# Two streams of 64 gathered rows, mixed by 64-row products, and shorter lags in a recommendation tower

**Trace summary.** The page is one execution under the profiler, slowest core; times in us unless marked ns, Lnnn a source line. Parts: engine busy times, 40 slices in busy tenths (PEclk is TensorE's granted clock), DMA queues, the critical chain, the costliest instruction groups (busy, mean ns, idle before and its releaser), DMA issues.

```text
span 181.6 us, 5111 instructions
## 1 busy us (share of the span) xinstructions
PE 156.6 (86%) x1888; PEld 120.1 (66%) x1888; DVE 118.1 (65%) x300; ACT 98.0 (54%) x413; POOL 101.0 (56%) x108
## 2 busy tenths in 40 slices
PE   0288979799796887999999989999998999789894
PEld 0275865468584665656899864779986658585573
DVE  2818645588796599249874996696499669860300
ACT  3005634568674648157947675486677643623052
POOL 1777777777777777777777777777770000000000
PEclk9999999999997897599999999999999999999999
DMA  3531716341111111111111111111010000000000
GB/s 95 187 86 30 289 52 219 125 144 27 31 28 26 32 24 29 25 31 30 24 33 25 31 29 25 29 22 28 23 29 7 0 0 5 0 0 4 0 0 0
DMA packets 5295, 8.27 MB, mean 46 GB/s; under 512 B 2400, under 2 KB 3100, under 8 KB 5021
## 3 DMA queue, kind: packets, MB, share of 16 engines
q0 software_dynamic: 3328, 3.41, 8.2%
q1 hardware_dynamic: 1949, 4.62, 7.6%
HBM read 8.03 MB, written 0.00 MB: 44 GB/s over the span
## 4 chain that ended last, share of the span: by engine, by line
PE 36%; POOL 23%; DVE 16%; issue 14%; ACT 7%; DMA 2%; DVEq 0%; ACTq 0%; SPq 0%
POOL emb L313 23%; PE ps_p L432 11%; PE ps_y L397 7%; PE ps_p L450 5%; DVE z L897 4%; PE ps_u L386 3%; DVE y_var L879 3%; ACT u_sq L628 2%; DVE y L872 2%; PE ps_z L410 2%; PE ps_u L476 2%; PE ps_y L492 1%; DVE rows L889 1%; DMA emb<-tbl,idx 1%; DMA idx_base<-base 1%
## 5 line engine op out<-in xcount | busy, mean ns | idle before, releaser
L313 POOL DMA_INDIRECT emb<-tbl,idx x104 | 100.8, 969 | 35.0 <-issue 31.4
L397 PE MATMUL ps_y<-wsi,u_norm 128*128 128x192 f32 (+4 forms) x256 | 47.3, 332 | 0.0
L397 PEld LDWEIGHTS ps_y<-wsi,u_norm 128*128 128x128 f32 x256 | 41.9, 206 | 5.2 <-issue 2.1
L872 DVE SCALAR_TENSOR_TENSOR y<-ps_y,vec,shift 128x512 f32<-128x512 f32 x32 | 23.9, 746 | 22.0 <-PE ps_y L397 22.0
L628 ACT ACTIVATE u_sq<-ps_u 128x128 f32<-128x128 f32 x104 | 27.3, 279 | 11.8 <-PE ps_u L386 11.7
L621 ACT COPY emb_t<-ps_u 128x256 f32<-128x256 f32 (+1 forms) x32 | 10.5, 328 | 32.8 <-PE ps_u L376 32.7
L642 ACT ACTIVATE y_sq<-y 128x512 f32<-128x512 f32 x32 | 20.0, 624 | 9.1 <-DVE y L872 9.1
L386 PE MATMUL ps_u<-ws_c,emb_t 64*128 64x128 f32 x208 | 23.8, 337 | 0.9 <-ACT emb_t L621 0.5
L386 PEld LDWEIGHTS ps_u<-ws_c,emb_t 64*128 64x128 f32 x208 | 17.1, 214 | 9.6 <-issue 5.6
L879 DVE TENSOR_REDUCE y_var<-y_sq 128x16 f32<-128x512 f32 x32 | 21.7, 678 | 0.8 <-ACT y_sq L642 0.8
L432 PE MATMUL ps_p<-wl,z_t 128*128 128x512 f32 x40 | 21.7, 656 | 0.4 <-ACT z_t L675 0.4
(11 more groups left out here) (87 smaller groups left out, 168.3 us busy)
## 6 DMA issues: line engine op xcount, KB each, us to landing
emb<-tbl,idx POOLq DMA_INDIRECT x104, 2.4
wl<-wl_chunks SPq DMA_DIRECT2D x1, 1280.0 KB, 5.4
w_top<-w SPq DMA_DIRECT2D x1, 1280.0 KB, 5.7
dense<-dense_t SPq DMA_DIRECT2D x1, 512.0 KB, 3.8
w_top<-w SPq DMA_DIRECT2D x1, 512.0 KB
pick<-picks SPq DMA_DIRECT2D x1, 255.0 KB, 2.8
wsi_raw<-wsi_rows SPq DMA_DIRECT2D x1, 208.0 KB, 2.5
wd<-wd_t SPq DMA_DIRECT2D x1, 128.0 KB, 2.7
```

Of the source, the lines that this page charges most:

```text
L313: pool.indirect_dma_start(emb[:, k, :], None, tbl, bass.IndirectOffsetOnAxis(ap=idx[:, g:g + 1], axis=0),).then_inc(gathered[q], 16)
L397: mm = nc.tensor.matmul(flat[:, lo:hi], u_norm[:, tile, :], wsi[:, tt, b0:b1, :], start=(n == 0), stop=(n == len(parts) - 1), skip_group_c ...
L872: nc.vector.scalar_tensor_tensor(y[:, m % 2, :, :], ps_y[m % 2][:, :, :], col("gs"), shift[:, :].unsqueeze(1).broadcast_to([128, BANK_B, P ...
```

**Old kernel.**

| | before |
|---|---|
| median of 3 runs | 182.4 us (181.58 to 182.67) |
| profiled execution: its own time, its span | 183.37 us, 181.6 us |
| mean granted TensorE clock of it | 0.972 |
| busy: PE, PEld | 156.6 us (86%), 120.1 us (66%) |
| busy: DVE, ACT, POOL | 118.1 us (65%), 98.0 us (54%), 101.0 us (56%) |
| chain of waits by engine | PE 36%, POOL 23%, DVE 16%, issue 14%, ACT 7%, DMA 2% |

**Task.**

```python
x = layer_norm(dense @ Wd.T, gd, bd)                                  # 512 x 128
y = layer_norm(jnp.einsum('bnd,ed->bne', e, Ws), gs, bs)              # e: 512 x 26 x 64, gathered
y = jnp.einsum('bne,pn->bep', y, Wsi)                                 # 26 features to 32
y = swapaxes(layer_norm(y, gsi, bsi), 1, 2)
T = concatenate([x[:, None, :], y], axis=1)                           # 512 x 33 x 128
Z = jnp.einsum('bnd,bmd->bnm', T, T)
out = layer_norm(Z[:, TRIL_I, TRIL_J] @ Wl.T, gl, bl)[:, :384]
h = maximum(concatenate([out, dense], axis=1) @ W_top1 + b_top1, 0.0)
h = maximum(h @ W_top2 + b_top2, 0.0)
return h @ W_top3
```

**Patch.**

- Each tile of 128 gathered rows now holds two streams of 64 partitions: the upper 64 carry other samples (8 of each bank of 16) than the lower. The mix of a bank is 4 parts, each a pair of 64-row products, one per stream, into two PSUM banks; a part covers at most 4 samples where it covered 6.
- The pair banks now take four of the eight PSUM banks; turn and projection of a group share two banks (they had four, two for each parity). A projection therefore waits until the group before it has been scaled.
- The mix comes 2 steps after the turn (it was 3), the pairs 3 (it was 5). The later stages of a round are spread anew, and the transpose of the pairs is in two halves at two steps. On VectorE, a bank's inverse and scale come in the same step as its shift and sum, not one step later.
- All rounds are written out; the last round's layer and both last top networks come after the steps, with the top network of round 2 undivided between them.

The core of the diff (the helper functions of indices and the unchanged bodies with renamed arguments are left out):

```diff
-PATTERN_B = PATTERN * 128 // NF
-BLK = 6
+HALF = 64
+BLK = 4
...
-W_LAG = 3
-Z_LAG = 5
-COPY_Z = Z_LAG + GROUPS
-TURN_Z = COPY_Z + 1
-LAYER = COPY_Z + 2, COPY_Z + 3
-NORM = COPY_Z + 4
-TOP1 = COPY_Z + 5, COPY_Z + 6
-TOP2 = COPY_Z + 7
-TOP2_OUT = COPY_Z + 8
+MIX = 2
+PAIR = MIX + 1
+STEPS = ROUNDS * GROUPS
+TURN_Z = PAIR + GROUPS, PAIR + GROUPS + 1
+TURN_PAIRS = {TURN_Z[1] + 1: (0, 1), TURN_Z[1] + 2: (2, 3), TURN_Z[1] + 3: (4,)}
+LAYER = {at + 1: chunks for at, chunks in TURN_PAIRS.items()}
+STATS = max(LAYER) + 1
+TURN_L = STATS + 1
+TOP1 = {TURN_L + 1: (0, 1), TURN_L + 2: (2, 3)}
+TOP2 = max(TOP1) + 1
+RELU2 = TOP2 + 1
+LAST = ROUNDS - 1
+Z_PACKS = (0, 1), (2, 3, 4)
...
+    n = BANK_B // 2
     mm, base = m % (BANKS // 2), PATTERN * (m // (BANKS // 2))
     parts = []
-    for tt in range(BANK_B * NF * mm // 128, (BANK_B * NF * (mm + 1) - 1) // 128 + 1):
-        first, last = 128 * tt // NF, (128 * tt + 127) // NF
-        lo, hi = max(first, BANK_B * mm), min(last, BANK_B * mm + BANK_B - 1)
-        parts.append((base + tt, tt, P * (lo - BANK_B * mm), P * (hi + 1 - BANK_B * mm), lo - first, hi + 1 - first))
+    for tt in range(n * NF * mm // HALF, (n * NF * (mm + 1) - 1) // HALF + 1):
+        first, last = HALF * tt // NF, (HALF * tt + HALF - 1) // NF
+        lo, hi = max(first, n * mm), min(last, n * mm + n - 1)
+        parts.append((base + tt, tt, P * (lo - n * mm), P * (hi + 1 - n * mm), lo - first, hi + 1 - first))
     return parts
...
-        ps_u = ps("ps_u", [128, 2, 2, 512 // E, E])
-        ps_y = [ps(f"ps_y{i}", [128, BANK_B, P]) for i in range(2)]
+        ps_u = ps("ps_u", [128, 2, GT, E])
+        ps_y = ps("ps_y", [128, 2, 2, 512])
         ps_z = ps("ps_z", [128, 512])
         ps_p = ps("ps_p", [128, 512])
...
+        def h1_bank(c):
+            return (ps_u[:, 0, 0, :], ps_u[:, 1, 0, :], ps_y[:, 1, 1, 0:BT], ps_z[:, 0:BT])[c]
+        def h2_bank(c):
+            return ps_y[:, c, 1 - c, 0:BT]
+        def y_bank(g):
+            return ps_y[:, g % 2, :, 0:BANK_B // 2 * P]
...
+            def turn_gathers(g):
+                r, q = divmod(g, GROUPS)
+                pe.wait_ge(gathered[q], 16 * len(group_tiles(q)) * (r + 1))
+                wait(pe, u_scaled, g - 1)
+                wait(pe, emb_copied, g)
                 for i, k in enumerate(group_tiles(q)[::2]):
-                    mm = nc.tensor.transpose(ps_u[:, q % 2, 0, i, :],
+                    mm = nc.tensor.transpose(ps_u[:, 0, 2 + i, :],
                                              emb[:, k:k + 2, :].rearrange("p k d -> p (k d)"), identity[:, :])
                 mm.then_inc(emb_turned, 1)
-            def project(t, q):
-                pe.wait_ge(emb_copied, count(GROUPS, t, q + 1))
-                for i in range(len(group_tiles(q)) // 2):
+            def project(g):
+                pe.wait_ge(emb_copied, g + 1)
+                wait(pe, u_scaled, g)
+                for i in range(len(group_tiles(g % GROUPS)) // 2):
                     for half in range(2):
                         rows_of = slice(D * half, D * (half + 1))
-                        mm = nc.tensor.matmul(ps_u[:, q % 2, half, i, :], emb_t[rows_of, q % 2, i, :], ws_c[rows_of, :],
+                        mm = nc.tensor.matmul(ps_u[:, half, i, :], emb_t[rows_of, g % 2, i, :], ws_c[rows_of, :],
                                               start=True, stop=True)
                 mm.then_inc(u_mm, 1)
-            def mix_features(t, m):
-                pe.wait_ge(u_scaled, count(GROUPS, t, m + 1))
-                wait(pe, y_shifted, count(BANKS, t, m - 1))
-                parts = bank_parts(m)
-                flat = ps_y[m % 2][:, :, :].rearrange("p b r -> p (b r)")
+            def mix_features(g):
+                pe.wait_ge(u_scaled, g + 1)
+                wait(pe, y_shifted, g - 1)
+                parts = bank_parts(g % BANKS)
                 for n, (tile, tt, lo, hi, b0, b1) in enumerate(parts):
-                    mm = nc.tensor.matmul(flat[:, lo:hi], u_norm[:, tile, :], wsi[:, tt, b0:b1, :],
-                                          start=(n == 0), stop=(n == len(parts) - 1), skip_group_check=True)
+                    for w in range(2):
+                        rows_of = slice(HALF * w, HALF * (w + 1))
+                        mm = nc.tensor.matmul(ps_y[:, g % 2, w, lo:hi], u_norm[rows_of, tile, :], wsi[rows_of, tt, b0:b1, :],
+                                              start=(n == 0), stop=(n == len(parts) - 1), skip_group_check=True)
                 mm.then_inc(y_mm, 1)
-            def pairs(t, m):
-                pe.wait_ge(y_scaled, count(BANKS, t, m + 1))
...
+            def step(s):
+                if live(s):
+                    turn_gathers(s)
+                for r, chunks in due_of(s, TURN_PAIRS):
+                    pe.wait_ge(u_scaled, min(s - 1, STEPS))
+                    turn_pairs(r, chunks, ps_u[:, 1, 2:4, :].rearrange("p a b -> p (a b)"))
+                if live(s - 1):
+                    project(s - 1)
+                if live(s - MIX):
+                    mix_features(s - MIX)
+                if live(s - PAIR):
+                    pairs(s - PAIR)
+                for r, chunks in due_of(s, LAYER):
+                    if chunks[0] == 0:
+                        wait(pe, h2_ready, r)
+                    pe.wait_ge(zt_copied, len(TURN_PAIRS) * r + chunks[0] // 2 + 1)
+                    interaction_layer(r, chunks, ps_p[:, :])
+                if due(s, TURN_L):
+                    turn_layer(round_at(s, TURN_L), ps_p[:, :])
+                for r, chunks in due_of(s, TOP1):
+                    top1(r, chunks)
+                if due(s, TOP2):
+                    top2(round_at(s, TOP2))
...
+            for s in range(STEPS + PAIR):
+                step(s)
+            top1(LAST - 1, (0, 1, 2, 3))
+            turn_pairs(LAST, (0, 1, 2, 3), ps_y[:, 0, 0, :])
+            turn_pairs(LAST, (4,), ps_y[:, 0, 1, :])
+            for c in range(CHUNKS):
+                pe.wait_ge(zt_copied, len(TURN_PAIRS) * LAST + c // 4 + 1)
+                interaction_layer(LAST, (c,), ps_y[:, 1, 0, :])
+            top2(LAST - 1)
+            late_top1(DENSE_K)
+            turn_layer(LAST, ps_y[:, 0, 0, :])
+            pe.wait_ge(h2_ready, LAST)
+            output(0, BT * LAST)
+            late_top1(LAYER_K)
+            late_top2()
+            pe.wait_ge(late_h2_ready, 1)
+            pe.wait_ge(out_copied, 1)
+            output(BT * LAST, B)
...
+            def step(s):
+                if live(s):
+                    copy_gathers(s)
+                for r, chunks in due_of(s, TURN_PAIRS):
+                    copy_pairs(r, chunks[0] // 2, chunks, ps_u[:, 1, 2:4, :].rearrange("p a b -> p (a b)"))
+                if due(s, TOP2):
+                    relu1(round_at(s, TOP2))
+                if due(s, RELU2):
+                    relu2(round_at(s, RELU2))
+                if live(s - 1):
+                    square_u(s - 1)
+                    root_u(s - 1)
+                if due(s, STATS):
+                    root_l(round_at(s, STATS))
+                if live(s - MIX):
+                    square_y(s - MIX)
+                if s % GROUPS == PAIR - 1 and live(s):
+                    place_x(s // GROUPS)
+                if live(s - PAIR) and (s - PAIR) % BANKS in Z_LAST:
+                    copy_z(s - PAIR)
+                if due(s, TURN_L):
+                    scale_l(round_at(s, TURN_L), ps_p[:, :])
+                if live(s - MIX):
+                    root_y(s - MIX)
...
+            def turn_z(r, n):
+                if n == 0:
+                    dve.wait_ge(z_copied, len(Z_COPIES) * (r + 1))
+                j = P // 2 * n
+                a = nc.vector.transpose(z[:, j:j + P // 2, :], z_raw[:, :, 1 + j:1 + j + P // 2].rearrange("p b j -> p j b"))
+                if n == 1:
+                    wait(dve, z_packed, len(Z_PACKS) * r)
+                    a = nc.vector.transpose(z_sums[:, 0:P], z_raw[:, :, 0])
+                a.then_inc(z_ready, 1)
...
+            def step(s):
+                if due(s, STATS):
+                    stats_l(round_at(s, STATS), ps_p[:, :])
+                if live(s - MIX):
+                    shift_y(s - MIX)
+                if live(s - 1):
+                    invert_u(s - 1)
+                    scale_u(s - 1)
+                if live(s - MIX):
+                    sum_y(s - MIX)
+                for n, lag in enumerate(TURN_Z):
+                    if due(s, lag):
+                        turn_z(round_at(s, lag), n)
+                        pack_z(round_at(s, lag), n)
+                if due(s, STATS):
+                    scale_l(round_at(s, STATS), ps_p[:, :])
...
+                if live(s - MIX):
+                    invert_y(s - MIX)
+                    scale_y(s - MIX)
             place_wsi()
-            run(dve, step)
+            for s in range(STEPS + PAIR):
+                step(s)
+            for n in range(2):
+                turn_z(LAST, n)
```

(121 more changed lines are left out.)

463 lines of the change are left out of this document (128 added, 335 removed).

**Forecast.** TensorE was taken to limit the body. First transposes near 55 us plus 3 x 33.5 us gave 155.5 us; 22.0 us behind and about 1.5 us delay made a span of 179 us, median 179.5, range 172 to 188.

**Effect.** The edit cost 8.2% of the run time.

The kernel became slower: 197.31 us median (195.89 to 199.60, 4 runs) against 182.35 us (181.58 to 182.67, 4 runs) of the kernel before on the same chip, a ratio of 1.082 with a 95% interval of 1.074 to 1.090. The profiled execution took 195.89 us, its span is 194.1 us. Some executions of a kernel are over 1.5% slower than its quickest; medians and ranges in this document are over all executions, while ratios and losses leave the slow ones out. The loss of a kernel is its median, so taken, minus that of the kernel before timed beside it: for the changed kernel 196.62 - 182.35 = 14.3 us.

The account below looks back on a forecast made before the run.

Parts of the forecast that it names:

- the slow case: Whole kernel: tight chain sets the step, periods 36.5 us, last transpose at 164.5, time 188 us; slower by over 1%: 0.32.
- 64-row products seem to run two at a time: Mix on TensorE: sixteen 64-row products take 1.1 to 1.4 us a bank; 3 us less taken over 32 banks.
- the sum: Whole kernel: first transposes at 55 us, three periods of 33.5 us, 22.0 us behind, 1.5 us delay; span 179 us.
- Lags: Pairs: two steps earlier, a step being 4.2 us; round 0's transposes start about 9 us earlier, near 55 us.
- round 0 is paced by its gathers alone: First round: paced by its gathers, so its transposes of the pairs start about 9 us earlier, near 55 us.
- Coupling: Steps of the body: a tight chain of 3.3 us in 4.2 us, overfilled by top-network halves or a transpose.
- the three full periods: Between the four rounds' transposes: each loses perhaps 1 us to the tight chain, eating the mix's gain; periods near 33.5 us.
- the chain of a bank: Shift, square, sum and scale of a bank plus root and inverse: 3.3 us in a step of 4.2 us.
- The periods stay near 33.5 us, and the last transpose starts at 155.5 us: Rounds of the body: mix gain and coupling loss offset; last transpose at 55 + 3 x 33.5 = 155.5 us.
- Delays the turn of the layer by about 1.5 us: Tail: round 2's top network, packed behind the last transpose, adds about 1.5 us to the 22.0 us there.
- the tight chain of a bank: Body, slow case: a bank's shift-to-scale chain, 3.3 us in a 4.2 us step, sets the step; periods 36.5 us.

**Why the prediction was wrong.**

The forecast was 179.5 us, 172 to 188, faster more likely than not; measured were 197.3 us, outside even the slow case of 188 us. The changed kernel's loss against the kernel before is 14.3 us, taken as in the section on the result, like every loss below; it can differ by a little from the difference of two medians. The step that failed: the new order of TensorE's work, with the turn of the gathered rows at the head of a step, was put at nothing.

**Main cause.** In the changed kernel the turn of the next group stands at the head of TensorE's step and waits for VectorE to scale a group projected one step earlier. TensorE executes its list in order, so the projection, the mix and the pairs behind the turn wait with it. Moving the turn to the head, and nothing else, made the kernel before some 21 us slower (201.9 to 207.1 us against 180.7 to 182.4 us), with 23.0 us of waits of the turn for the scaling where it had 2.0, at nearly the same clock (0.966 against 0.972). Putting it back behind the mix, and its copy on ScalarE behind the squares, took 8.9 us off the loss of a version of the changed kernel with 128-row products and unshared banks (196.9 to 188.2 us), and its last group is turned at 145.3 instead of 150.9 us, against 144.5 in the kernel before. In the changed kernel as it stands, the shared banks put the same wait ahead of the projection too. With 128-row products, undoing the sharing alone left the time (197.5 to 196.9 us), since the turn still waited. That with sharing kept, moving the turn would not help either is argued, not run; so how the loss of the changed kernel divides between the order and the sharing stays open.

**Second cause.** Round 2's top network stands undivided between the last pairs and the turn of round 3's pairs. With four fifths of its first layer and three quarters of its second left out, the kernel took 193.3 instead of 197.3 us, its loss was 10.6 instead of 14.3 us, and 23.8 instead of 28.3 us of its span followed the start of the last pairs. These 3.7 and the 8.9 us make 12.6 of the 14.3 us lost. That is an estimate, since the two were measured in different kernels; the other 1.7 us are not attributed.

**The clock is part of both.** It was granted at 0.851 of full, against 0.972. With products that nobody reads put into TensorE's waits it was 1.0, the kernel took 192.5 instead of 197.3 us, and its loss was 11.2 instead of 14.3 us. So about 3 us are paid through the clock, and they overlap the two causes, since the waits came first. The clock is not the main cause: with products, banks and lags as before and the turn still first, it was 0.965 and the loss 13.4 us. The Trainium skill, in "TensorE: Matmul & The Clock Gate", section "A second HAM failure mode: psum-queue depth-cycling", describes, for another kernel, frequent short idle times between groups of matmuls that make the clock swing between its two levels. This trace agrees on the swing: the clock went from 1.0 to 0.5 at about 60, 94 and 128 us, behind waits of 1.18, 1.88 and 1.88 us.

**Point by point.**
- *"64-row products seem to run two at a time":* right. Sixteen took 1.03 us at full clock, where eight of 128 rows took 1.33 us. The forecast of 1.1 to 1.4 us a bank was even a little too careful: the mix was busy for 39.5 us in all instead of 47.3, where the sum took 3 us off. But the gain bought nothing that the times resolve: with the 128-row mix put back the kernel took 197.5 us, the changed one 197.3. The Trainium skill ("TensorE: Matmul & The Clock Gate", section "The mechanism" of its part on packing small matmuls) says that products in different row groups overlap; these rows agree.
- *Lags: "transposes start about 9 us earlier, near 55 us":* they started at 63.5 us against 64.46. This is the largest gap in the sum, 8.5 us of the 15.1 by which the span missed. The lags themselves did nearly what was forecast: with the long ones put back the transposes started at 70.5 us, 7.0 us later. What failed is the idea that round 0 is paced by its gathers alone. Between 12 and 30 us TensorE was busy 12.55 us at a clock of 0.59, before 16.20 us at 1.00. With the turn at the head, TensorE waits for gathers and scaling with the projection ready behind; putting the turn back behind the mix, in the version with 128-row products and unshared banks, moved these transposes from 64.0 to 58.8 us.
- *Coupling: "the three full periods lose perhaps 1 us each":* the mechanism was wrong. I looked at the chain of a bank (shift, square, sum, scale), which the lags tighten. Put back, the long lags gave nothing (198.9 us; and 189.5 against 188.2 us with the turn late). The chain that bound was that of a group, through the scaling into the next turn. It was in the diff, as the first line of the step and as a wait on the scaling count, and I costed neither. The chain of a bank is there as well: the pairs waited 11.0 us for VectorE's scaled rows, 1.0 us before. In the body that took nothing that longer lags give back. At the end, where no turns are left, it shows: the last pairs wait 4.07 us for it, against 2.25 us with the long lags, and of the 7.0 us that the short lags bring at the start 1.4 us remain at the last transposes.
- *"The periods stay near 33.5 us, and the last transpose starts at 155.5 us":* it started at 167.0 us, 11.5 us later: 8.5 us from the start of the first, 2.9 us from the gaps between the rounds, which were 37.4, 36.4 and 29.7 us. The sum had a flaw of its own. It counts three gaps of 33.5 us, 100.5 us in all, but the kernel before had 36.8, 33.5 and 24.8 us, 95.1 in all. So the forecast allowed 5.4 us of slowing between the rounds without saying so, and the measured 103.4 us are 8.3 us more than before.
- *"Delays the turn of the layer by about 1.5 us":* the mechanism was right and the size was not. The tail from the last transpose was 27.1 us, 5.1 us more than before and 3.6 us more than the forecast had. I had counted only the stretch between statistics and turn, not that this network must end before the packed pairs are turned.
- *The slow case, periods of 36.5 us and 188 us:* its periods resemble the first two measured (37.4 and 36.4 us), but that is luck: it named the tight chain of a bank, and the chain of a group is what bound.

**What to carry to other kernels.**

On an engine that executes in order, the head of a step is the dearest place for a wait: count, for each wait in a step's new order, how much of the engine's own work lies between the producer's issue and the wait, and compare it with the time through the other engines. A shared buffer and an early place in the order are two locks on the same door; undoing one of them can show nothing, so a null result from one undo doesn't clear it. Work moved out of the body should be moved into a wait, not onto the end: here it cost about 4 of the 14 us. And when a stage is split in two, compare like with like: only its first half marks the same place as the whole stage before.

**What the runs showed of the hardware.**

- The granted clock of TensorE went with its waits: 0.851 in the changed kernel's profiled execution (0.851 to 0.904 over its four), and 1.0 (0.990 to 1.0) with the same products and the waits filled. With 128-row products it was 0.913 to 0.955, so the products may have a share of their own; the time did not follow (197.5 against 197.3 us).
- Useless work made a kernel faster: with 260 more records on TensorE the loss was 11.2 instead of 14.3 us.
- At the low clock the sixteen products of a mix took 1.81 us (at 64.5 us, clock 0.50) against 1.03 us at full clock (88.54 us), less than double.
- Idle time shown as "issue" in this profile can be a plain wait for another engine: the changed kernel's turn stood 1.88 us under that name and started 0.10 us after the scaling that it waits for.
